# One-time weight work in pieces and later, more unread products on TensorE, and another order of all stages

**Profile.** One profiled execution on the slowest core, in us unless ns is written; L12 is line 12 of the kernel. 1 busy time (PEld: TensorE's weight loads), 2 busy tenths in 40 slices (PEclk: granted clock), 3 DMA queues, 4 the chain that ended last, 5 costly groups with the idle time before them and its releaser, 6 DMA issues.

```text
span 797.9 us, 15767 instructions
## 1 busy us (share of the span) xinstructions
PE 709.2 (89%) x4546; PEld 479.7 (60%) x4546; DVE 622.7 (78%) x2410; ACT 503.7 (63%) x998; POOL 433.8 (54%) x470
## 2 busy tenths in 40 slices
PE   4799899989998799997678998999999999999994
PEld 2566667766664357663455665656655666666672
DVE  5768899999888536577899998899999987786331
ACT  2366665655552136651467888779789897787662
POOL 4757244773565600227887888788758523223222
PEclk8569899999999699998598999999999999999998
DMA  7920000000000013320020422333302223323200
GB/s 213 358 84 13 8 16 14 24 19 7 5 5 3 4 52 96 85 77 20 7 61 6 98 49 41 65 66 67 66 10 58 65 66 66 66 62 67 67 13 8
DMA packets 60209, 43.42 MB, mean 54 GB/s; under 512 B 28652, under 2 KB 55484, under 8 KB 59868
## 3 DMA queue, kind: packets, MB, share of 16 engines
q1 hardware_dynamic: 51196, 36.07, 17.9%
q0 software_dynamic: 7200, 4.17, 2.4%
q10 hardware_dynamic: 1728, 2.18, 1.0%
HBM read 31.38 MB, written 13.47 MB: 56 GB/s over the span
## 4 chain that ended last, share of the span: by engine, by line
PE 36%; DVE 16%; issue 8%; ACT 3%; POOL 2%; DMA 2%; DVEq 0%; SPq 0%; POOLq 0%; ACTq 0%
PE psum L954 9%; PE psum L1466 7%; PE psum L1467 5%; PE psum L1444 3%; PE psum L1667 2%; PE psum L1473 2%; DVE scratch L1134 1%; PE psum L889 1%; PE psum L1649 1%; DVE stats L1837 1%; DVE scratch L1304 1%; ACT scratch L1041 1%; DMA prob<-share_buf 1%; DVE xt L1114 1%; POOL uu L823 1%
## 5 line engine op out<-in xcount | busy, mean ns | idle before, releaser
L1041 ACT ACTIVATE scratch<-psum,fb 128x512 f32<-128x512 f32 (+2 forms) x288 | 174.0, 665 | 50.6 <-PE psum L1467 34.9
L864 POOL TENSOR_TENSOR prob<-prob,scratch 128x256 f32<-128x256 f32 (+2 forms) x126 | 81.0, 643 | 121.5 <-DVE scratch L1304 116.6
L954 PE MATMUL psum<-scratch,w_fw 128*64 128x256 f32 (+2 forms) x1152 | 140.2, 381 | 2.6 <-ACT scratch L1041 1.3
L823 POOL DMA_INDIRECT uu<-expert_out,slot_i x80 | 84.1, 1052 | 74.4 <-issue 66.4
L1405 POOL DMA_INDIRECT slots_buf<-xt,slot_i x80 | 78.8, 985 | 63.9 <-DVE slot_i L2102 37.6
L954 PEld LDWEIGHTS psum<-scratch,w_fw 128*64 128x64 f32 x1152 | 79.5, 138 | 45.7 <-issue 13.9
L1391 POOL DMA_INDIRECT emb<-in_table,w_ids x64 | 63.7, 996 | 37.8 <-DVE stats L1837 15.3
L1466 PE MATMUL psum<-kh,fw_hi 128*128 128x512 f32 x176 | 77.3, 439 | 4.0 <-ACT scratch L1041 4.0
L1304 DVE SCALAR_TENSOR_TENSOR scratch<-psum,w_fb,X 128x256 f32<-128x256 f32 (+1 forms) x119 | 53.5, 458 | 23.5 <-PE psum L954 22.9
L1467 PE MATMUL psum<-kh,fw_lo 128*128 128x512 f32 x176 | 70.4, 400 | 0.0
L1731 ACT ACTIVATE prob<-psum 128x292 f32<-128x292 f32 (+1 forms) x160 | 55.2, 395 | 16.3 <-PE psum L1530 13.0
(11 more groups left out here) (281 smaller groups left out, 1677.2 us busy)
## 6 DMA issues: line engine op xcount, KB each, us to landing
X<-share_buf SPq DMA_DIRECT2D x32, 512.0 KB, 5.7
slots_buf<-zeros SPq DMA_DIRECT2D x8, 352.0 KB
expert_out<-zeros SPq DMA_DIRECT2D x8, 352.0 KB, 5.0
out<-H SPq DMA_DIRECT2D x16, 128.0 KB
X<-in_patches ACTq DMA_DIRECT2D x3, 576.0 KB, 6.6
slots_buf<-xt,slot_i POOLq DMA_INDIRECT x80, 2.1
uu<-expert_out,slot_i POOLq DMA_INDIRECT x80, 2.4
emb<-in_table,w_ids POOLq DMA_INDIRECT x64
```

Of the source, the lines that this page charges most:

```text
L823: pool.indirect_dma_start(yg[b % 2][0:rows, s, :], None, expert_out, bass.IndirectOffsetOnAxis(slot_i[0:rows, b, (s + 1) % SLOTS:(s + 1) % ...
L864: pool.tensor_tensor(total[t % 2][:, 0:z], total[t % 2][:, 0:z], part[m % PARTS][:, 0:z], ALU.add).then_inc(sem("summed"), 1)
L954: last = pe.matmul(bank(6 + n % 2)[h * D:(h + 1) * D, 0:z], w["fw2"][:, e * J + j, :], hid[(J * n + j) % (J * UNITS)][:, h * z:(h + 1) * z ...
L1041: act.activation(hid[m % (J * UNITS)][:, 0:z], bank(2 + m % 4)[:, 0:z], ACT.Gelu, bias=fb1[:, e * J + j:e * J + j + 1]).then_inc(sem("gelu ...
```

**Old kernel.**

| what | value |
|---|---|
| time, median of 3 runs (range) | 800.52 us (799.48 to 803.96) |
| the profiled execution: time, span | 799.72 us, 797.9 us |
| mean granted TensorE clock | 0.933 of full |
| TensorE (PE) matmuls busy | 709.2 us, 89% |
| VectorE (DVE) busy | 622.7 us, 78% |
| ScalarE (ACT) busy | 503.7 us, 63% |
| GpSimd (POOL) busy | 433.8 us, 54% |
| fills (line L1473) | 132 matmuls, 249.7 to 371.0 us |
| TensorE's share of the chain that ended last | 36% |
| VectorE's share of it | 16% |

**Task.**

```python
h = concat([patchify(x) @ tok_W.T + tok_b, txt_W[x_txt] + pe])      # (16, 548, 64)
# layer 0: attention with relu in place of softmax, two-layer MLP, layernorm, then top-1 MoE
n = layernorm(h); Q, K, V = n @ wq + bq, n @ wk + bk, n @ wv + bv
R = h_in + relu(Q @ K.T * scale) @ V
a = layernorm(R + relu(R @ w1 + b1) @ w2 + b2)
idx = argmax(softmax(x @ gate_w)); pos = place of each token in its expert, dropped past capacity
y = (relu(buf @ w1[e] + b1[e]) @ w2[e] + b2[e])[idx, pos] * prob    # 8 experts, hidden 256
# layer 1: linear attention of 16 heads (k and v normalised per head), then top-2 MoE
kv = einsum('bhnd,bhne->bhde', norm(k), norm(v)) / N; out = q @ kv
y = sum over the 2 best of 8 experts of share[e] * (gelu(norm_e(x) @ W1[e] + b1[e]) @ W2[e] + b2[e])
```

**Change tried.** The split of the first MoE's up weights into a high and a low part goes by 512 columns in four pieces, each released by its own piece of the centring; the second MoE's split gets a semaphore of its own. `low_moe` moves from place 187.6 to 730.6 in VectorE's order, `high_moe` from 180.8 to 226.2 in ScalarE's. There are 72 fills (20 and 52 in the two lists) where there were 44 (16 and 28), and they no longer have entries in the table of moves. All bases, and nearly all entries of the tables, have other numbers.

```diff
-        POOL_ONCE = ((540, "low_w", 0),)
+        POOL_ONCE = ((540, "low_w", 0), (540.1, "low_w", 1), (540.2, "low_w", 2), (540.3, "low_w", 3))
...
-        FILLS_A = (598.59, 618.25, 639.37, 640.99, 664.91, 671.9, 686.57, 690.06, 696.2, 700.31, 723.39, 728.2, 731.2, 733.55, 756.22, 770.26)
+        FILLS_A = (86.816, 90.691, 128.189, 228.858, 579.443, 584.696, 616.831, 678.964, 688.087, 692.501, 696.084, 699.666, 703.249, 709.099, 713.206, 715.091, 716.977, 722.303, 726.41, 728.295)
...
+        FILLS_B = (-69.052, -67.838, -66.625, -65.411, -64.198, -62.984, -61.771, -60.557, -59.344, -58.13, -56.917, -55.703, -54.49, -53.276, -52.062, -50.849, -49.635, -48.422, -47.208, -45.995, -44.781, -43.568, -42.354, -39.344, 82.098, 83.312, 84.525, 85.739, 86.952, 88.166, 89.379, 90.593, 91.806, 93.02, 94.233, 95.447, 101.755, 105.163, 108.998, 110.252, 111.506, 112.76, 116.259, 117.513, 118.767, 120.021, 121.275, 122.529, 124.643, 128.31, 135.043, 136.48)
...
-            def low_w(_):
-                pool.wait_ge(sem("high_w"), 1)
-                pool.tensor_tensor(split["ew1"][1][:], ew1, split["ew1"][0][:].bitcast(F32), ALU.subtract).then_inc(sem("low_w"), 1)
+            def low_w(c):
+                pool.wait_ge(sem("high_w"), c + 1)
+                cols = slice(c * 512, (c + 1) * 512)
+                pool.tensor_tensor(split["ew1"][1][:, cols], ew1[:, cols], split["ew1"][0][:, cols].bitcast(F32), ALU.subtract).then_inc(sem("low_w"), 1)
...
-                    pe.wait_ge(sem("low_w"), 1)
+                    pe.wait_ge(sem("low_w"), 4)
...
-            def high_w(_):
-                act.wait_ge(sem("centred"), 4)
-                act.activation(split["ew1"][0][:], ew1, ACT.Identity).then_inc(sem("high_w"), 1)
+            def high_w(c):
+                act.wait_ge(sem("centred"), c + 1)
+                cols = slice(c * 512, (c + 1) * 512)
+                act.activation(split["ew1"][0][:, cols], ew1[:, cols], ACT.Identity).then_inc(sem("high_w"), 1)
...
-                act.activation(split["fw1"][0][:], fw1, ACT.Identity).then_inc(sem("high_w"), 1)
+                act.activation(split["fw1"][0][:], fw1, ACT.Identity).then_inc(sem("high_moe"), 1)
...
-                dve.wait_ge(sem("high_w"), 2)
+                dve.wait_ge(sem("high_moe"), 1)
```

More of the change, by code:

```diff
@@ L259, in early_fusion_kernel @@
         DVE_ONCE = ((39.1, "prep", 0), (176.25, "late_weights", 0), (715.75, "moe_gains", 0), (762.5, "low_moe", 0))
[L260 to L268, removed]
+        POOL_ONE = ((-22.125, "gather_a"), (-5, "gather_b"), (104.875, "offset"), (325, "scatter_a"), (358.25, "scatter_b"))
@@ new lines, in early_fusion_kernel @@
+        PE_ONE = ((103.25, "t1"), (119.625, "q"), (134.25, "scores0"), (138.25, "scores1"), (143.625, "scores2"), (146.375, "attend_a"),
+                  (152.25, "scores3"), (159.125, "attend_b"), (157, "scores4"), (163.25, "attend_c"), (168.75, "o_turn"), (189.25, "t2"),
+                  (195.375, "ffn1"), (207.375, "ffn2"), (217.125, "y_turn"), (267.875, "t3"), (273.625, "gate"), (271.277, "count"))
+        ACT_ONE = ((31.25, "roots1"), (64.09, "twin"), (105.25, "k_high"), (122, "q_high"), (136.125, "relu0"), (140.625, "relu1"), (145, "relu2"),
+                   (153.75, "relu3"), (159, "relu4"), (165.875, "o_copy"), (191.125, "stack2"), (198.875, "ffn_relu"), (209.875, "y_copy"),
+                   (230.875, "root2"), (252, "root3"), (270.375, "stack3"))
@@ L269, in early_fusion_kernel @@
+        DVE_ONE = ((26, "norm1a"), (58.583, "norm1b"), (109.875, "k_low"), (127.625, "q_low"), (180.625, "resid"), (225.75, "norm2a"),
+                   (238.625, "norm2b"), (247.5, "norm3a"), (264.875, "norm3b"), (267.207, "gate"), (271.25, "place"))
         MOE, DOWN_LAG, GELU_LAG, WEIGH_LAG, SUM_LAG, BACK_LAG, FINISH_LAG = 170, 1.5, 0.75, 2.5, -0.5, 12.75, 12
         B_START, B_STEP, B_READY = -9, 2, -82
-        FILLS_A = (598.59, 618.25, 639.37, 640.99, 664.91, 671.9, 686.57, 690.06, 696.2, 700.31, 723.39, 728.2, 731.2, 733.55, 756.22, 770.26)
@@ new lines, in early_fusion_kernel @@
+        PE_MOVED = {("attend_a", 0): 21.199, ("attend_a", 1): 4.485, ("attend_a", 6): 4.452, ("attend_a", 7): -6.3, ("attend_a", 13): -6.132,
+                    ("attend_a", 14): 6.047, ("attend_a", 15): 9.761, ("attend_b", 0): 11.588, ("attend_b", 4): 3.155, ("attend_b", 9): -3.656,
+                    ("attend_b", 11): -6.933, ("attend_b", 13): -10.183, ("attend_b", 14): 1.463, ("attend_b", 15): 6.83, ("attend_c", 0): 12.999,
+                    ("attend_c", 5): -3.56, ("attend_c", 9): -4.611, ("attend_c", 11): -4.226, ("attend_c", 14): 3.997, ("attend_c", 15): 5.741,
+                    ("b_back", 0): -29.86, ("b_back", 1): -28.653, ("b_back", 2): -28.307, ("b_back", 3): -24.147, ("b_back", 4): -22.228,
+                    ("b_back", 5): -20.513, ("b_back", 6): -19.259, ("b_back", 7): -18.005, ("b_back", 8): -17.152, ("b_back", 9): -16.504,
+                    ("b_back", 10): -16.083, ("b_back", 11): -14.305, ("b_back", 12): -15.239, ("b_back", 13): -12.749, ("b_back", 14): -12.46,
+                    ("b_back", 15): -10.318, ("b_back", 16): -5.703, ("b_back", 17): -0.078, ("b_back", 18): 3.729, ("b_back", 19): 3.992,
+                    ("b_back", 20): 10.813, ("b_back", 21): 9.223, ("b_back", 22): 13.033, ("b_back", 23): 13.835, ("b_back", 24): 16.058,
+                    ("b_back", 25): 15.584, ("b_back", 26): 16.823, ("b_back", 27): 17.244, ("b_back", 28): 17.664, ("b_back", 29): 18.084,
+                    ("b_back", 30): 18.431, ("b_back", 31): 17.342, ("b_down", 0): -29.671, ("b_down", 1): -28.184, ("b_down", 2): -28.959,
+                    ("b_down", 3): -24.39, ("b_down", 4): -22.471, ("b_down", 5): -20.551, ("b_down", 6): -18.837, ("b_down", 7): -17.583,
+                    ("b_down", 8): -16.329, ("b_down", 9): -15.68, ("b_down", 10): -15.032, ("b_down", 11): -14.202, ("b_down", 12): -14.62,
+                    ("b_down", 13): -11.697, ("b_down", 14): -11.277, ("b_down", 15): -9.135, ("b_down", 16): -6.992, ("b_down", 17): -0.625,
+                    ("b_down", 18): 3.362, ("b_down", 19): 2.987, ("b_down", 20): 8.308, ("b_down", 21): 7.933, ("b_down", 22): 11.309,
+                    ("b_down", 23): 12.326, ("b_down", 24): 17.242, ("b_down", 25): 16.066, ("b_down", 26): 17.465, ("b_down", 27): 18.295,
+                    ("b_down", 28): 18.715, ("b_down", 29): 19.136, ("b_down", 30): 19.556, ("b_down", 31): 18.38, ("b_turn", 0): -31.865,
+                    ("b_turn", 1): -33.049, ("b_turn", 2): -31.189, ("b_turn", 3): -32.574, ("b_turn", 4): -25.943, ("b_turn", 5): -25.597,
+                    ("b_turn", 6): -23.784, ("b_turn", 7): -21.865, ("b_turn", 8): -19.945, ("b_turn", 9): -18.23, ("b_turn", 10): -16.976,
+                    ("b_turn", 11): -16.123, ("b_turn", 12): -15.475, ("b_turn", 13): -13.579, ("b_turn", 14): -13.997, ("b_turn", 15): -14.415,
+                    ("b_turn", 16): -14.734, ("b_turn", 17): -11.072, ("b_turn", 18): -8.929, ("b_turn", 19): -5.985, ("b_turn", 20): -4.993,
+                    ("b_turn", 21): -4.411, ("b_turn", 22): -3.618, ("b_turn", 23): -4.688, ("b_turn", 24): 2.702, ("b_turn", 25): 6.941,
+                    ("b_turn", 26): 7.932, ("b_turn", 27): 13.042, ("b_turn", 28): 11.451, ("b_turn", 29): 11.775, ("b_turn", 30): 14.089,
+                    ("b_turn", 31): 14.714, ("b_up", 0): -30.893, ("b_up", 1): -30.16, ("b_up", 2): -29.083, ("b_up", 3): -25.529,
+                    ("b_up", 4): -25.061, ("b_up", 5): -23.37, ("b_up", 6): -21.45, ("b_up", 7): -19.736, ("b_up", 8): -18.021, ("b_up", 9): -16.767,
+                    ("b_up", 10): -15.914, ("b_up", 11): -15.265, ("b_up", 12): -14.845, ("b_up", 13): -12.0, ("b_up", 14): -12.115,
+                    ("b_up", 15): -11.51, ("b_up", 16): -10.065, ("b_up", 17): -7.922, ("b_up", 18): -5.366, ("b_up", 19): -4.374, ("b_up", 20): 0.432,
+                    ("b_up", 21): 4.329, ("b_up", 22): 4.986, ("b_up", 23): 9.15, ("b_up", 24): 12.297, ("b_up", 25): 13.543, ("b_up", 26): 14.435,
+                    ("b_up", 27): 16.454, ("b_up", 28): 17.652, ("b_up", 29): 18.482, ("b_up", 30): 18.902, ("b_up", 31): 19.323, ("back", 0): 1.457,
+                    ("back", 1): -1.197, ("back", 2): -1.315, ("back", 3): -3.713, ("back", 4): -1.07, ("back", 5): -5.12, ("back", 6): -2.641,
+                    ("back", 7): -3.746, ("back", 8): -1.789, ("back", 9): -4.651, ("back", 10): 4.315, ("back", 11): 5.909, ("back", 12): 13.361,
+                    ("back", 13): -2.045, ("back", 14): -15.492, ("back", 15): -27.921, ("back", 16): -37.2, ("back", 17): -59.783,
+                    ("by_proj", 1): 7.174, ("by_proj", 3): 10.226, ("by_proj", 14): -3.737, ("by_q", 0): -2.944, ("by_q", 1): 2.651,
+                    ("by_q", 2): -2.832, ("by_q", 3): 9.053, ("by_q", 4): -2.017, ("by_q", 12): -2.107, ("by_q", 14): -5.776,
```

(39 more changed lines are left out.)

486 lines of the change are left out of this document (194 added, 292 removed), and 194 rows, old and new, of tables (ACT_MOVED, DVE_MOVED, PE_MOVED).

**Forecast.** Over most of the span two engines share the limit, TensorE and VectorE in the second ramp. 800.5 - 5 (second ramp) - 1 (first ramp) - 2.3 (weight split) = 792 us, between 781 and 802 us.

**Outcome.** Run time stayed within half a per cent, down by 0.39%.

The changed kernel takes 796.16 us (median of 20 runs, 792.64 to 801.82) where the kernel before takes 799.67 us (median of 20 runs, 795.85 to 804.83). The ratio is 0.9961 with a 95% interval of 0.9944 to 0.9978: 3.5 us, or 0.39%, less. A later comparison, with the kernel unaltered, gave 0.9980 (0.9962 to 0.9999), 1.7 us less by the medians. So it is a gain, and a small one.

A forecast was written before the change was run, and what follows sets the result against it.

The forecast's parts named there:

- second ramp: Second stage, 360 to 400 us: fills hold the clock, key and value weight products run faster; 5 us less.
- first ramp: First stage, 20 to 60 us: low clock; two fills before the first transposes were given 1 us less.
- weight split: Second MoE's low part, 2,048 columns on VectorE, moves from first batches to first stage's idle end; 2.3 us less.
- new order: New order of all stages: counted as zero, with a wide spread.
- pieces of low_w: Rounding cut into four pieces: a few fixed costs on ScalarE and GpSimd, off the path; no size given.
- way to the other side: Second ramp: fills miss the clock, cost double, delay ready work; ramp grows some 6 us, 806 us; chance of slower 0.15.

The follow-up runs named there:

- the reverse kernel: First stage, one-time weight work and first list of fills as in the kernel before, everything from the experts on as changed: 802.73 us, ratio 1.0034.

**Why the prediction was wrong.**

The forecast was 792 us, 8.3 us less, as the sum of 5 us from a second ramp at full clock, 1 us from the first ramp, 2.3 us from the weight split leaving the first batches, and nothing from the new order. The direction was right, and 796.16 us lies in the range of 781 to 802 us; but the kernel became only 3.5 us faster (1.7 us in a second comparison), less than half of the forecast. The step that failed is the largest term, the 5 us of the second ramp: by the traces its fills are worth about 0.6 us. The 2.3 us of the weight split were not found either.

**The main cause of the outcome.** The gain is small because a TensorE at full clock in the second ramp ends its work earlier and then waits longer for what VectorE paces. Without the 28 fills there, the clock from 380 to 400 us is 0.56 rather than 1.00, and yet from the experts' first transposes to the last gram product (near the end of the second stage's attention) it takes 416.1 us, against 415.5 and 415.4 us in two traces with the fills. Five other kernels with the same fills took 413.7 to 417.0 us there, so no trace with them is more than 2.4 us ahead. By the medians the kernel without the fills took 798.67 us (0.9987 of before, interval 0.9959 to 1.0015) rather than 796.16 us (0.9961, interval 0.9944 to 0.9978). Their two traces end 2.5 us apart too, and 1.8 us of that arose before the experts, where both programs are the same.

**The second ramp, forecast at 5 us.** The first half of the mechanism was right: 28 fills fitted in, the clock went from 0.50 to 1.00 from 380 to 400 us, and the product over the key and value weights went from 2.63 to 1.49 us. That this is the kernel's time was wrong. The prediction multiplied the saving of one batch's products by the batches in the stretch, and named VectorE's saturation only as an upper limit. VectorE had worked 17.88 us of those 20 before the change and works 18.84 us after it. At the end of the ramp, a block of products ends 1.6 us earlier with the fills than without; TensorE then waits 2.98 us rather than 2.10 us for a ScalarE step that stands behind one waiting for VectorE, and its next product starts 0.8 us earlier. The prediction also took all 28 fills as new, where the kernel before already had 12 in this stretch.

**The weight split, forecast at 2.3 us.** The term was VectorE's time for the same columns, counted in full as time of the kernel. With the split put back at its old place the kernel took 794.85 us as the median of twelve runs that spread from 788.43 to 803.43 us, 1.3 us less than the changed kernel where the forecast wanted 2.3 us more. The spread is too wide to call the sign shown. At the new place VectorE had idle time, but GpSimd was issuing the last scatters without a gap, and one of them took 2.72 us rather than 0.97 beside VectorE's 2.28 us instruction. The row of the last ten scatters took 13.2 us rather than 11.5. That cost did not reach the experts in the changed kernel's trace: they stood behind fills for 2.0 us after their first rows had landed. What the move is worth in all stays open.

**The pieces of low_w, counted as off the path.** They were not. GpSimd ran three of them right behind three offsets, and a VectorE instruction of usually 280 ns took 6.2 us until that run was over, with TensorE idle for 5.5 us; before the change the same kind of instruction took 4.1 us, beside the undivided piece and the offset behind it. With the pieces set apart from each other the five VectorE instructions took 4.0 us rather than 7.0, TensorE's wait was 2.5 us, and the kernel took 793.92 us (0.9929, interval 0.9905 to 0.9954), 2.2 us less than the changed kernel; the two intervals overlap by 0.001. Here, cutting an instruction in pieces that stood in a row freed nobody. The Trainium skill, page "SBUF — State Buffer", section "SBUF: two separate sides", says that VectorE and GpSimd share a pair of ports under an exclusive lock: whichever starts first keeps it for its whole instruction while the other waits, and on VectorE's side an instruction with two inputs in SBUF takes part against a GpSimd instruction that reads SBUF. The trace agrees as to who waits for whom (the scalar_tensor_tensor with both inputs in SBUF began behind GpSimd's first and was held; the scatter began behind the 2.28 us tensor_tensor and was held), with one thing to add: the hold of 6.2 us went over six instructions of GpSimd, three of 0.87 us and three of 1.25 us.

**The first ramp, forecast at 1 us.** The clock came back at about 44 us rather than 53 us, most of it without the four fills: with them out it came back at about 44 to 48 us, and the kernel took 797.59 us (0.9984, interval 0.9965 to 1.0002). One execution of the unchanged kernel had a full clock from 0 to 60 us, began the experts 3.1 us earlier than another, and ended 0.8 us earlier; the 8 executions of it with a high mean clock had a median of 798.74 us, the 88 others 798.84 us. This speaks against the ramp's clock as a source of much time, and is not a measurement of the term.

**The new order, counted as zero.** It pulls the second stage's attention forward, so that its last gram product comes 8.9 us earlier, of which the earlier start of the experts is 3.3 us. From there to the last transposes it then takes 86.9 us rather than 80.8, and the end comes only 2.8 us earlier. TensorE is full from 660 to 780 us in both kernels, so this lead is work exchanged, not work saved.

**The way to the other side,** that fills stand in front of ready work, was named for the second ramp; what the runs show is in front of the experts, and in both kernels. Their first transposes started 2.3 us after their first rows had landed before the change and 2.0 us after them with it, each time behind a row of fills. In a kernel of the old first and the changed second half, with 81 matmuls of fills in front of the experts rather than 69, it was 6.6 us: the experts began at 288.3 us rather than 283.3 us with nearly the same last scatter, and it took 802.73 us (1.0034). With 48 such matmuls they began 0.1 us after the rows had landed. No run took the excess out of the changed kernel alone.

**What stays open.** Which part carries the 3.5 us. In the first two traces the experts begin 3.3 us earlier after the change, and from there to the last transposes it takes 502.4 us rather than 501.9; in a second pair they begin 0.7 us earlier, and the rest takes 502.4 us rather than 504.2. The changed first half alone came out at 1.0003, and the reverse kernel was spoilt by its 81 matmuls. The amounts of the parts (1 to 3 us) are near what these comparisons resolve; the intervals of most neighbours overlap. Why the time from the experts' start to the last transposes differs by 2.3 us between two executions of the kernel before was not explained.

**What to carry to other kernels.**

A higher granted clock is worth only what the other engines can take up: before counting a faster matmul as time, look in the same window at what ends TensorE's next wait, and at how busy that engine is. One-time work that is moved to where its own engine is idle also has to miss the other engine's unbroken rows; ask for each long VectorE or GpSimd instruction what the other of the two does then, and put pieces apart, not in a row. Fills in front of a wait for data should end before the data can land: compare the end of the fills with the landing of the data, not with the last issue. And when a run is to tell the worth of one change, measure the stretch in which the two programs differ, since a difference of the medians also holds what arose elsewhere.

**What the runs showed of the hardware.**

- VectorE's scalar_tensor_tensor of 128x64, usually 280 ns, took 6.2 us, 6.6 us (a second trace) and 5.9 us (on another line, with the second MoE's split put back) beside an unbroken run of six tensor_tensor instructions of GpSimd, and 4.1 us in the kernel before. The hold spans several GpSimd instructions.
- An indirect DMA issued by GpSimd took 2.5 to 2.9 us rather than 0.97 us beside a VectorE tensor_tensor of 128x2048, in each of the seven traces that have that instruction among the scatters.
- In the changed kernel the granted clock was 0.55 from 764 to 768 us and 0.60 from 768 to 772 us, behind a stretch of 72- and 36-column products; with two fills of three 512-column products among them it stayed at 1.00.
- The same program got a full clock from 0 to 60 us in one traced execution and 0.50 from 20 to 40 us in another.
